# A four-layer cross-attention kernel: the feed-forward stage and the single-head stage in one program, the latter's weight products from split operands, its context read back from a copy stored by the first stage

## What was changed

Three things change.

One: `run(first, mlp, single)` puts the single-head phase into the program of the first two. Its head runs inside the feed-forward's last block. SP loads the four weights there, two at a time through two places in memory. ACT and DVE split w_k, w_q and w_v at slices 4, 8 and 11 into HI and LO (`scalar_head`, `vector_head`). PE transposes w_o in the four gaps that are free in the last block (`tensor_head`), and ACT and DVE split it from PSUM. All its buffers get fixed places (`L1_AT`) over those of the feed-forward that are used up by then.

Two: `fold` makes its products from split operands, 48 float32r matmuls for each product in place of 16 float32 ones. The second one waits, bank by bank, for the feed-forward's last additions (`dve_o`).

Three: the first stage stores its split, transposed context `cT` (1 MB for an item) to DRAM (only this stage has a `c_out`); the single-head phase loads it from there into one of two buffers, and no longer transposes and splits `cin`. Its loop now holds two items.

```diff
@@ attention_phase
                 sp.dma_start(cin[:], rows_of(ctx_in, vf + 1)).then_inc(sem["c_in"], 16)
             if ph.then and v == NB - 1:
                 ph.then.sync_head(sp, 0)
+            if F and "c_st" in sem:
+                sp.wait_ge(sem["dve_T"], ahead(v, u))
+                sp.dma_start(L["c_out"][bass.ds(vf * P, P)].rearrange("p (h k s) -> p h k s", h=2, k=KC),
+                             cT[:].bitcast(F32)).then_inc(sem["c_st"], 16)
...
                 high(v, u, "x", xT)
+                if "c_st" in sem:
+                    act.wait_ge(sem["c_st"], vf * 16 + 16)
                 high(v, u, "c", cT)
@@ mlp_phase
             sp.dma_start(xo[:], rows4(x_in, u)).then_inc(sem["xres_in"], 16)
+            if not N:
+                ph.then.sync_head(sp)
...
                 nc.scalar.activation(gT[j % G_RING][:, HI], gf[:, j % G_RING], ACT.Copy).then_inc(sem["act_gh"], 1)
+                if not N:
+                    ph.then.scalar_head(act, j)
...
                     if N and 2 * i + half < T4:
                         turn(pe, u + 1, 2 * i + half)
+                    elif 2 * i + half < KC:
+                        ph.then.tensor_head(pe, 2 * i + half)
                     down(pe, u, NJ - LAG + i, range(2 * half, 2 * half + 2))
@@ single_head_phase
+    def context(sp, n, i):
+        sp.dma_start(cT2[i][:].bitcast(F32), c_split[bass.ds(n * P, P)].rearrange("p (h k s) -> p h k s", h=2, k=KC)
+                     ).then_inc(sem[f"c_in{i}"], 16)
+    def sync_head(sp):
+        sp.wait_ge(prev.sem["w_lo"], prev.weights_split)
+        load_raw(sp, "k")
+        sp.wait_ge(prev.sem["pe_x"], prev.turned)
+        load_raw(sp, "q")
+        sp.dma_start(alpha[:], A["L1_xattn_alpha"].partition_broadcast(P)).then_inc(sem["al_in"], 16)
+        sp.wait_ge(prev.sem["out_st"], 16)
+        sp.dma_start(xin[:], rows_of(x_in, 0)).then_inc(sem["x_in"], 16)
+        sp.wait_ge(sem["raw_lo"], 1)
+        load_raw(sp, "o")
+        sp.wait_ge(sem["raw_lo"], 2)
+        load_raw(sp, "v")
+        sp.wait_ge(prev.sem["pe_fc"], prev.slices)
+        context(sp, 0, 0)
+    SPLIT_AT = {4: ("k", 4, None), 8: ("q", 8, None), 11: ("v", None, 4)}
+    def scalar_head(act, j):
+        if j in SPLIT_AT:
...
+            nc.scalar.activation(split[n][:, HI], raw[n][:], ACT.Copy).then_inc(sem["raw_hi"], 1)
+        if j == NJ:
+            for k in range(KC):
+                act.wait_ge(sem["pe_wt"], k + 1)
+                nc.scalar.activation(split["o"][:, HI, k], ps[:, B_W, :], ACT.Copy).then_inc(sem["raw_hi"], 1)
...
+    def vector_head(dve, j):
+        if j in SPLIT_AT:
+            n = SPLIT_AT[j][0]
+            dve.wait_ge(sem["raw_hi"], "kqv".index(n) + 1)
+            nc.vector.tensor_tensor(split[n][:, LO], raw[n][:], split[n][:, HI], ALU.subtract).then_inc(sem["raw_lo"], 1)
...
+    def tensor_head(pe, k):
+        if k == 0:
+            pe.wait_ge(sem["w_in_o"], 16)
+            pe.wait_ge(prev.sem["dve_x"], prev.turned)
+        else:
+            pe.wait_ge(sem["raw_lo"], 3 + k)
+        for o in range(KC):
+            last = nc.tensor.transpose(ps[:, B_W, o * P:(o + 1) * P], raw["o"][:, o, k * P:(k + 1) * P], ident[:])
+        last.then_inc(sem["pe_wt"], 1)
...
-        def fold(l, r):
+        def fold(i, l, r):
             for j in range(KC):
-                for o in range(KC):
-                    last = nc.tensor.matmul(ps[:, j, :], l[:, o, j * P:(j + 1) * P], r[:, o, :], start=(o == 0), stop=(o == KC - 1))
+                if i == 1:
+                    pe.wait_ge(prev.sem["dve_o"], prev.added - KC + j + 1)
+                for a, (la, ra) in enumerate(PAIRS):
+                    for o in range(KC):
+                        last = nc.tensor.matmul(ps[:, B_A[i] + j, :], l[:, la, o, j * P:(j + 1) * P], r[:, ra, o, :],
+                                                start=(a == 0 and o == 0), stop=(a == 2 and o == KC - 1))
...
-        def body(vf, vb, F, B, N):
+        def body(vf, vb, F, B, N, par, m):
+            cT = cT2[par]
             if F:
-                pe.wait_ge(sem["dve_T"], vf * (2 * TT) + TT)
+                pe.wait_ge(sem[f"c_in{par}"], m * 16 + 16)
...
-            if N:
-                turn_all(vf + 1, 0, vb)
@@ build
-        run(first, mlp)
-        run(single_head_phase(nc, c, A, hid[1], hid[2], places("l1", {})))
+        single = single_head_phase(nc, c, A, hid[1], hid[2], c_split, places("l1", L1_AT, SMALL + 2112), mlp)
+        first.then, mlp.then = mlp, single
+        run(first, mlp, single)
```

More of the change, by code:

```diff
@@ L234, in attention_phase @@
         signals += "mask_in ek_w dve_mask "
+    if L.get("c_out") is not None:
+        signals += "c_st "
     if W_T:
@@ L978, in mlp_phase @@
     ph = Phase(al)
+    ph.then = None
     w1 = [al.sb(f"w1_{i}", [P, 2, KC, D], F32R) for i in range(4)]
@@ L1152, in body @@
                     high(act, u + 1, t)
+            else:
+                ph.then.scalar_head(act, NJ)
         bodies(act, body)
@@ L1206, in body @@
                                         ALU.subtract).then_inc(sem["dve_g"], 1)
+                if not N:
+                    ph.then.vector_head(dve, j)
             if N:
@@ L1209, in body @@
                     low(dve, u + 1, t)
+            else:
+                ph.then.vector_head(dve, NJ)
             dve.wait_ge(sem["pool_res"], u * T4 + T4)
@@ L1301, in mlp_phase, with single_head_phase @@
     ph.tensor_head, ph.tensor_fill, ph.sem = tensor_head, tensor_fill, sem
+    ph.turned, ph.slices, ph.added, ph.last = NBLK * T4, NBLK * NJ, NBLK * T4, (NBLK - 1) * NJ
+    ph.weights_split = len(wunits) - N_POOL
     return ph
-def single_head_phase(nc, c, A, x_in, x_out, al):
+def single_head_phase(nc, c, A, x_in, x_out, c_split, al, prev):
     ps, ident = c["ps"], c["ident"]
@@ L1333, in bodies @@
     def bodies(eng, body):
[L1335 to L1339, removed]
-    def sync(sp):
[L1342 to L1346, removed]
-        def body(vf, vb, F, B, N):
+        body(0, None, True, False, True, 0, 0)
@@ new lines, in bodies @@
+        with eng.Fori(0, NB // 2 - 1) as u:
+            body(u * 2 + 1, u * 2, True, True, True, 1, u)
+            body(u * 2 + 2, u * 2 + 1, True, True, True, 0, u + 1)
+        body(NB - 1, NB - 2, True, True, False, (NB - 1) % 2, (NB - 1) // 2)
+        body(NB, NB - 1, False, True, False, NB % 2, None)
+    def context(sp, n, i):
+        sp.dma_start(cT2[i][:].bitcast(F32), c_split[bass.ds(n * P, P)].rearrange("p (h k s) -> p h k s", h=2, k=KC)
+                     ).then_inc(sem[f"c_in{i}"], 16)
@@ L1468, in body @@
                 for t in range(TT):
-                    low(vf + 1, 1, xT, t)
+                    low(vf + 1, t)
         bodies(dve, body)
-    def tensor(pe):
[L1474 to L1489, removed]
-            for t in range(TT):
-                turn(n, which, xin if which else cin, t, behind)
-        def fold(l, r):
-            for j in range(KC):
-                for o in range(KC):
-                    last = nc.tensor.matmul(ps[:, j, :], l[:, o, j * P:(j + 1) * P], r[:, o, :], start=(o == 0), stop=(o == KC - 1))
-                last.then_inc(sem["pe_a"], 1)
[L1500 to L1503, removed]
-        pe.wait_ge(sem["w_in_o"], 16)
-        pe.wait_ge(sem["dve_T"], TT)
-        for k in range(KC):
-            for o in range(KC):
-                last = nc.tensor.transpose(ps[:, 4 + k, o * P:(o + 1) * P], raw["o"][:, o, k * P:(k + 1) * P], ident[:])
-            last.then_inc(sem["pe_wt"], 1)
-        pe.wait_ge(sem["w_in_v"], 16)
-        pe.wait_ge(sem["act_wt"], KC)
@@ new lines, in tensor_head, with turn_all @@
+    def tensor_head(pe, k):
+        if k == 0:
+            pe.wait_ge(sem["w_in_o"], 16)
+            pe.wait_ge(prev.sem["dve_x"], prev.turned)
+        else:
+            pe.wait_ge(sem["raw_lo"], 3 + k)
+        for o in range(KC):
+            last = nc.tensor.transpose(ps[:, B_W, o * P:(o + 1) * P], raw["o"][:, o, k * P:(k + 1) * P], ident[:])
+        last.then_inc(sem["pe_wt"], 1)
+    def tensor(pe):
+        def turn_all(n, behind=None):
+            pe.wait_ge(sem["x_in"], n * 16 + 16)
+            for t in range(TT):
+                if behind is not None:
+                    if t == 0:
+                        pe.wait_ge(sem["dve_T"], n * TT - 1)
+                    else:
+                        pe.wait_ge(sem["dve_O"], behind * TT + TT)
+                elif not isinstance(n, int) or n > 0:
+                    pe.wait_ge(sem["dve_T"], n * TT)
+                for k in range(KC):
+                    last = nc.tensor.transpose(ps[:, B_T[t], k * P:(k + 1) * P], xin[:, t, k * P:(k + 1) * P], ident[:])
+                last.then_inc(sem["pe_T"], 1)
+        def fold(i, l, r):
+            for j in range(KC):
+                if i == 1:
[4 more added lines that the diff above has]
+                                                start=(a == 0 and o == 0), stop=(a == 2 and o == KC - 1))
```

(5 more changed lines are left out.)

102 lines of the change are left out of this document (58 added, 44 removed).

## The program it belongs to

```python
# layer 0, second half: feed-forward
y = layer_norm(hidden, ln2_w, ln2_b)
y = gelu(y @ fc_w + fc_b, approximate=True)        # 512 -> 2048
return residual + (y @ proj_w + proj_b)            # 2048 -> 512

# layer 1: one head of width 512, h = 512
q = einsum('blh,oh->blo', h_english, w_q)
k = einsum('bsh,oh->bso', h_lojban, w_k)           # h_lojban is ctx_2048
v = einsum('bsh,oh->bso', h_lojban, w_v)
scores = einsum('blh,bsh->bls', q, k) / sqrt(h)
context = einsum('bls,bsh->blh', softmax(scores), v)
return h_english + alpha * einsum('blh,oh->blo', context, w_o)
```

## Where the time went without the edit

| | |
|---|---|
| median of 3 runs | 1910.78 us (1910.48 to 1911.17) |
| the profiled execution | 1908.39 us, of it span 1906.6 us |
| PE busy | 1732.1 us, 91% of the span |
| PEld (weight loads beside PE) | 1410.3 us, 74% |
| DVE, ACT, POOL busy | 1053.6, 958.3, 289.3 us |
| DMA | 220.20 MB, mean 115 GB/s |

### Its profile

The page is one execution under the profiler, slowest core; times in us unless marked ns, Lnnn a source line. Parts: engine busy times, 40 slices in busy tenths (PEclk is TensorE's granted clock), DMA queues, the critical chain, the costliest instruction groups (busy, mean ns, idle before and its releaser), DMA issues. The chain is left out here.

```text
span 1906.6 us, 34870 instructions
## 1 busy us (share of the span) xinstructions
PE 1732.1 (91%) x11889; PEld 1410.3 (74%) x11889; DVE 1053.6 (55%) x2930; ACT 958.3 (50%) x2488; POOL 289.3 (15%) x256
## 2 busy tenths in 40 slices
PE   4999999989999999699967899999998489999997
PEld 3778777778888888479956777777776377787885
DVE  5666666653422221134435778888876366666654
ACT  3666665563222222123225777777775156656563
POOL 3111111331321210000010001111012411111100
PEclk9999999999999999899977999999998699999999
DMA  6555555543101010313335234443431455555542
GB/s 201 161 156 155 163 158 166 172 166 115 67 1 66 0 45 0 132 67 121 110 107 146 69 94 103 108 111 76 95 79 50 158 168 160 166 155 165 163 142 83
DMA packets 129183, 220.20 MB, mean 115 GB/s; under 512 B 12397, under 2 KB 47690, under 8 KB 129098
## 3 DMA queue, kind: packets, MB, share of 16 engines
q1 hardware_dynamic: 129098, 219.09, 38.0%
HBM read 153.96 MB, written 65.08 MB: 115 GB/s over the span
## 5 line engine op out<-in xcount | busy, mean ns | idle before, releaser
L533 ACT ACTIVATE l_Pb<-ps,l_negmax 128x256 f32<-128x256 f32 x512 | 235.6, 473 | 205.4 <-DVE l_negmax L663 205.4
L640 DVE COPY l_PTb<-ps 128x512 f32<-128x512 f32 x256 | 176.4, 689 | 264.6 <-PE ps L879 264.2
L879 PEld LDWEIGHTS ps<-ident,l_Pb 128*128 128x128 f32 x2048 | 222.5, 142 | 104.8 <-issue 91.7
L879 PE MATMUL ps<-ident,l_Pb 128*128 128x128 f32 x2048 | 282.8, 282 | 1.3 <-ACT l_PTb L518 1.1
L530 ACT ACTIVATE l_Pb<-l_Pb,l_negmax 128x256 f32<-128x256 f32 x512 | 218.6, 497 | 94.2 <-DVE l_negmax L658 93.7
L829 PE MATMUL ps<-l_xT,l_wq 128*128 128x256 f32 x1152 | 215.4, 308 | 20.4 <-DVE l_E L719 6.4
L829 PEld LDWEIGHTS ps<-l_xT,l_wq 128*128 128x128 f32 x1152 | 165.9, 197 | 33.9 <-DVE l_E L719 13.0
L658 DVE CUSTOM_DVE_ANT_0 l_Pb<-ps,l_maskN 128x256 f32<-128x256 f32 x512 | 187.1, 420 | 1.0 <-issue 0.9
L1255 PE MATMUL ps<-mlp_w,mlp_gT 128*128 128x512 f32 x768 | 185.9, 391 | 0.0
L1238 PE MATMUL ps<-mlp_xT,mlp_w 128*128 128x512 f32 x768 | 183.6, 390 | 0.0
L518 ACT ACTIVATE l_PTb<-ps 128x512 f32<-128x512 f32 x256 | 151.6, 592 | 59.3 <-PE ps L879 57.1
(11 more groups left out here) (169 smaller groups left out, 2408.5 us busy)
## 6 DMA issues: line engine op xcount, KB each, us to landing
split<-l_E SPq DMA_DIRECT2D x64, 512.0 KB, 2.7
l_st<-split SPq DMA_DIRECT2D x128, 256.0 KB
l_cin<-in_ctx SPq DMA_DIRECT2D x32, 512.0 KB, 5.1
l_st<-split SPq DMA_DIRECT2D x128, 128.0 KB
hidden<-l_xo SPq DMA_DIRECT2D x24, 512.0 KB, 3.1
l_xin<-hidden SPq DMA_DIRECT2D x24, 512.0 KB, 4.2
l_xres<-hidden SPq DMA_DIRECT2D x24, 512.0 KB, 4.6
l_qst<-split SPq DMA_DIRECT2D x96, 128.0 KB
```

Source lines behind the costliest of these rows:

```text
L533: last = nc.scalar.activation(Pb[:, t, h], ps[:, B_A + t, (h % 2) * S:(h % 2 + 1) * S], ACT.Exp, bias=negmax[:, t, h:h + 1], accum_out=sum ...
L640: nc.vector.tensor_copy(PTb[:, sp_[1] % 2, 1, 2 * p:2 * p + 2, :], ps[:, B_PT + 1, :].rearrange("p (h s) -> p h s", h=2)).then_inc(sem["dv ...
L879: last = nc.tensor.transpose(ps[:, B_PT + kt, hh * S + t * P:hh * S + (t + 1) * P], Pb[:, t, 2 * p + hh, kt * P:(kt + 1) * P], ident[:])
```

## On the chip

The edit saved 1.7% of the run time.

The changed kernel takes **1878.15 us** (median of 4 runs, 1875.3 to 1880.74) against 1910.63 us (1909.66 to 1911.17): ratio 0.983, 95% interval 0.9813 to 0.9847, so 32.5 us less. A second set of 5 runs gave 1877.41 us against 1908.86 us (14 runs) of the kernel before, 31.5 us less. The forecast was 1879.7 us, its range 1876.5 to 1886.

What follows compares the result with a forecast made beforehand. TensorE's own work bounds the first stage and the single head's loop; the join between feed-forward and single head has idle time and clock 0.83. Join 25.6 plus loop 5.5: 1910.8 - 31.1 = 1879.7 us, range 1876.5 to 1886.

Steps and rivals of the forecast that it cites:

- The join: Feed-forward's last four down matmul groups to single head's first G: 36.3 us in place of 61.85, 25.6 us less.
- The fill pattern: Last four down with four groups of w_o transposes between them, priced from the third block's same pattern: 13.70 us.
- The loop: Single head's loop: context transposes leave TensorE, each item 0.79 us shorter, 7 x 0.79 = 5.5 us less.
- The bound of 1.03: Upper bound on the single head's loop gain: 1.03 us an item, 7 x 1.03 = 7.2 us.
- The first stage: Eight added context stores of 1 MB start E some 0.5 us late but stay hidden: 0 us, bounds 0 and 21.
- the cover: First stage: slack before E's late read-back would delay the product that takes the data, about 5.9 us.
- the rival that ends on the slow side: First stage: E's copy lands 9.8 us late or more in every item, kernel slower than before; 2%.
- The splits in the last block: Feed-forward's last block: ACT's and DVE's weight splits fit their idle time, nothing lost; 12.6 us without that cover.
- The total: Whole kernel: 25.6 + 5.5 = 31.1 us less, giving 1879.7 us; forecast chance 80%.
- keep its period: Rival, single head's loop: items get no shorter because the probabilities' transposes show no slack; 5.5 us stay, 1885.2 us; 6%.
- the feed-forward was not delayed: Denies the rival that splits make ACT and DVE late in three slices, up to 12.6 us, 1880 to 1892; 3%.
- the join closed: Denies the rival that w_o or another weight comes after TensorE wants it, 4.57 us, 1884; 3%.

Runs made afterwards that it cites:

- e_head_late: Changed kernel with the loads, splits and transposes of the single head's weights after the feed-forward instead of inside its last block; 1914.14 us, ratio 1.0023.
- e_fold32: Changed kernel with the folds from float32 operands again, 16 matmuls each; median 1879.15 us.
- e_one_store: Changed kernel with the context stored for item 0 alone, every item of the single head reading that copy; 1877.17 us, ratio 0.9825.
- e_store2: Changed kernel with each context store issued twice, 2 MB an item; 1878.69 us, ratio 0.9825.
- e_store4: Changed kernel with each context store issued four times, 4 MB an item ahead of E; 1919.9 us, ratio 1.0051.

## Review

### Why the prediction was right, and where it missed

**The join** (25.6 us forecast, 25.8 measured). The fill pattern took 776.39 - 762.92 = 13.5 us where the earlier trace rows had 13.7, the folds 798.16 - 776.39 = 21.8 as reckoned, the transposes 0.8. No wait for a load, clock 1.00. e_head_late shows that the step rests on the place of the head, e_fold32 that 5.7 us of it are the folds' form.

**The loop** (7 x 0.79 = 5.5 us forecast, 0.90 + 6 x 0.89 = 6.2 measured). The mechanism held, and the term was undersized. I counted only the transposes' own 0.79 us. The score product behind them is shorter too: from its start to the input's transposes 831.36 - 828.49 = 2.87 us, where before it was 858.25 - 855.29 = 2.96 behind the context's transposes. The bound of 1.03 held.

**The first stage** (nothing forecast, nothing measured). Right in its result, and for the reason given: e_one_store and e_store2. The sizes were not: the cover is 5.9 us on paper and about 4.5 us in the runs, and E, reckoned 0.5 us late in the item of the earlier trace rows, is 2.2 us late there. That the mean of six items is 0.5 too is luck. The price in the rival that ends on the slow side was wrong too: it was to decide from 9.8 us of lateness on, and e_store4 crosses it at 7.7 us. I also had the context out at 161.8 us; issued at 154.46, and with a median of 8.7 us from issue to landing, it is out at about 163.2.

**The splits in the last block** (nothing forecast). Right: the period of the slices stays 5.44 us, and TensorE waits for none of the splits.

**The total** (31.1 us forecast; 32.5 and 31.5 between the medians of the two sets, 30.5 between the profiled spans). Join and loop alone measure 25.8 + 6.2 = 32.0 us, 0.9 more than forecast, most of it the loop's. That the spans differ by less is not the sum's merit: the profiled pair adds 2.4 us on the last product and takes away 0.7 ahead of the join and 3.3 behind the single head. None of the three was in the sum. The first two go with the granted clock; the cause of the third stays open, and the medians leave little room for it.

None of the rivals came about as such. The loop did not keep its period, the feed-forward was not delayed, and the join closed.

### What to carry to other kernels

Where one stage ends in a chain of load, convert and transpose for the next, joining the programs is not enough: the chain has to be put into idle slots of the stage before, or it stands bare and the clock falls as well. When a transfer is put ahead of a hidden round trip, test the cover by doubling the transfer before counting on it; a slack of 5.9 us read from idle stretches came out at about 4.5 here. And read a change of a few us from the stage that it touches, between the same two instructions: the totals of single runs moved by more than that.

### What the runs showed of the hardware that was not expected

- A late operand can cost more than its lateness beyond the cover: 2.5 us more lateness (8.27 to 10.78 us) made TensorE's wait 2.6 us longer and an item 3.3 us (1.0 to 4.3).
- A short wait can cost half of what the trace shows as idle: 0.23 us for 0.45, which was idle time of the weight load while matmuls still ran.
- The same 12 matmuls of 128x512 took 3.06, 4.58 and 5.49 us in three executions, by where the fall of the clock met them.
- Moving 3 MB of stores from SP's to ACT's DMA queue brought E's read-back forward by only 10.78 - 9.11 = 1.7 us counted from E's issue, and by 0.7 us counted from the start of the item, as E itself left later.
